# Epsilon and the squared row sums of a layer norm, moved from VectorE to GpSimd in a transformer kernel

## The diff under test

VectorE's two kinds of `veps` instruction and its `zz` instruction are gone. `power` on GpSimd does their work in front of the power itself: for the first norm two products (`ze`, then `zz`) and one addition, for the others one addition. Constants for them are filled by two more memsets at the head of GpSimd's list. `center` now waits for `mv` and not for `veps`; `spread` waits until the former `veps` of its norm has been read, the first residual of a unit until the former `zz` is made. Nearly all entries of `STEP` change too, most by one or two slots.

```diff
-    "spread": (83, 95, 175),
-    "power": (80, 106, 176),
-    "apply0": (82, 85),
+    "spread": (83, 96, 175),
+    "power": (87, 103, 176),
+    "apply0": (87, 90),
-    "stats1": (94, 94, 94, 94),
+    "stats1": (95, 95, 95, 95),
-    "token_weight": (141,),
-    "token_bias": (143,),
+    "token_weight": (138,),
+    "token_bias": (161,),
...
+            gp.memset(eps[:, :], EPS).then_inc(filled, 1)
+            gp.memset(eps4[:, :], EPS / 4).then_inc(filled, 1)
...
             def power(k, n):
+                if k == 0:
+                    gp.wait_ge(res_ready, n * NT)
+                    nc.gpsimd.tensor_tensor(ze[:, :], res[:, :, E], eps4[:, :], ALU.mult).then_inc(ze_ready, 1)
+                    gp.wait_ge(ze_ready, n)
+                    nc.gpsimd.tensor_tensor(zz[:, :], ze[:, :], res[:, :, E], ALU.mult).then_inc(zz_ready, 1)
+                    gp.wait_ge(zz_ready, n)
+                gp.wait_ge(mv_ready[k], n)
+                nc.gpsimd.tensor_tensor(veps[:, k, :], mv[:, k, :, 1], (eps if k else zz)[:, :], ALU.add).then_inc(veps_ready[k], 1)
                 gp.wait_ge(veps_ready[k], n)
                 nc.gpsimd.tensor_tensor(rstd[:, k, :], veps[:, k, :], nhalf[:, :], ALU.pow).then_inc(rstd_ready[k], 1)
...
             def center(dst, src, k, t):
-                gp.wait_ge(veps_ready[k], t + 1)
+                gp.wait_ge(mv_ready[k], t + 1)
...
-            def spread(k, n, plus):
+            def spread(k, n):
                 dve.wait_ge(bn_ready[k], n * NT)
+                wait_later(dve, veps_ready[k], n - 1)
                 for i in range(NT):
                     ins = nc.vector.bn_aggr(mv[:, k, i, :], bn[:, k, i, :])
                 ins.then_inc(mv_ready[k], 1)
-                dve.wait_ge(mv_ready[k], n)
-                if plus is None:
-                    nc.vector.tensor_scalar(veps[:, k, :], mv[:, k, :, 1], EPS, None, ALU.add).then_inc(veps_ready[k], 1)
-                else:
-                    nc.vector.tensor_tensor(veps[:, k, :], mv[:, k, :, 1], plus, ALU.add).then_inc(veps_ready[k], 1)
...
-                    nc.vector.scalar_tensor_tensor(zz[:, :], res[:, :, E], EPS / 4, res[:, :, E], ALU.mult, ALU.mult) \
-                        .then_inc(zz_ready, 1)
-                    dve.wait_ge(zz_ready, t + 1)
-                    spread(0, t + 1, zz[:, :])
+                    spread(0, t + 1)
```

More of the change, by code:

```diff
@@ new lines @@
+    "relative": (35, 56, 73, 78),
+    "attend": (40, 59, 76, 81),
+    "residual": (40, 64, 76, 82),
+    "stats0": (72, 76, 83, 83),
+    "spread": (83, 96, 175),
+    "power": (87, 103, 176),
+    "apply0": (87, 90),
+    "norm1_weight": (92,),
+    "norm1_bias": (92,),
+    "stats1": (95, 95, 95, 95),
+    "apply1": (103, 111),
+    "norm2_turn": (143,),
+    "norm2_out": (141,),
+    "token_weight": (138,),
+    "token_bias": (161,),
+    "up": (147, 150, 154, 158),
+    "relu": (146, 150, 153, 157),
@@ L68 @@
     "down": (163, 165, 170, 172),
     "add": (172,),
[L70 to L72 removed]
+    "stats2": (173, 174, 174, 175),
+    "apply2": (175, 177),
+    "norm3_turn": (189,),
     "norm3_out": (189,),
[L74 to L80, removed]
+    "norm3_weight": (179,),
+    "norm3_bias": (180,),
@@ L81 @@
+    "project": (194, 198),
+    "queries": (194,),
+    "keys": (199,),
+    "split_q": (224, 226, 227, 230),
+    "split_k": (207, 207, 217, 229),
     "last_weight": (185,),
[L82 to L85, removed]
+    "last_bias": (187,),
+    "last_add": (199,),
+    "last_stats": (194,),
+    "last_spread": (197,),
     "last_power": (202,),
-    "last_apply": (203,),
-    "last_turn": (205,),
+    "last_apply": (205,),
+    "last_turn": (204,),
@@ L105 @@
[L105 to L109, removed]
+    "first_stats": (3, 3, 3, 5),
+    "first_spread": (11,),
+    "first_power": (10,),
+    "first_apply": (11, 36),
+    "first_turn": (46,),
+    "first_out": (44,),
@@ new lines @@
+    "first_token": (40,),
+    "first_project": (50, 56),
+    "first_queries": (50,),
+    "first_keys": (54,),
+    "first_split_q": (51, 55, 60, 65),
+    "first_split_k": (53, 56, 60, 70),
+    "head_high": (39, 39, 39, 39, 39, 39, 40, 40),
+    "head_low": (40, 47, 51, 56, 58, 61, 61, 68),
+    "head_first": (64, 64, 68, 68, 68, 78, 78, 86),
+    "head_silu": (63, 67, 67, 68, 70, 70, 84, 85),
+    "head_gate": (67, 69, 69, 71, 73, 80, 85, 90),
+    "head_square": (76, 80, 85, 89, 93, 97, 109, 115, 116, 127, 127, 138, 140, 158, 175, 179),
@@ L686, in _ @@
                 wait_later(dve, first_ready, b)
-                spread(3, b + 1, None)
+                spread(3, b + 1)
                 dve.wait_ge(rstd_ready[3], b + 1)
@@ L800, in _ @@
                     wait_later(dve, centered[1], t)
-                    spread(1, t + 1, None)
+                    spread(1, t + 1)
                 for t in due("add", 0, g, j):
@@ L814, in _ @@
                     wait_later(dve, centered[2], t)
-                    spread(2, t + 1, None)
+                    spread(2, t + 1)
                 for t in due("queries", 0, g, j):
@@ L834, in _ @@
                 for t in due("last_spread", 0, g, j):
-                    spread(3, B + OUTER[t] + 1, None)
+                    spread(3, B + OUTER[t] + 1)
                 for n in range(2 * CH):
```

49 lines of the change are left out of this document (15 added, 34 removed).

## What the kernel has to compute

```python
def _ln(x, w, b):
    m = jnp.mean(x, axis=-1, keepdims=True)
    v = jnp.mean(jnp.square(x - m), axis=-1, keepdims=True)
    return (x - m) * jax.lax.rsqrt(v + EPS) * w + b          # EPS = 1e-5
def layer(h, p):
    ...
    scores = jnp.einsum('blhd,bmhd->bhlm', q, k) * inv_sqrt_d
    w_avg = jax.nn.softmax(scores, axis=-1).mean(axis=1)     # mean over the heads
    new_w = jax.nn.softmax(CSCALE * w_avg + rel[None], axis=-1)
    sa = jnp.einsum('blm,bme->ble', new_w, h)
    h1 = _ln(h + sa, l1w, l1b)
    h2 = _ln(h1, l2w, l2b)
    ff = jax.nn.relu(h2 @ w1.T + b1_) @ w2.T + b2_
    return (_ln(h2 + ff, l3w, l3b), None)
x = x + layers(_layernorm(x));  x = x + ffn(_layernorm(x))
```

## Baseline

| what | value |
|---|---|
| median of 3 runs | 2704.5 us |
| profiled execution, its span | 2701.24 us, 2699.4 us |
| granted TensorE clock, mean | 0.994 of full speed |
| instructions | 88896 |
| PE row of the 40 slices | 6899999999999999999999999999999999988999 |
| DVE row | 6999999999999999999999999999999999963333 |
| ACT row | 5999999999999999999999999999999999972222 |
| POOL row | 3567765565555655655656556555566555544000 |
| chain that ended last, by engine | ACT 35%, DVE 35%, PE 19%, issue 9% |

### One profiled run, no edit

The page is one execution under the profiler, slowest core; times in us unless marked ns, Lnnn a source line. Parts: engine busy times, 40 slices in busy tenths (PEclk is TensorE's granted clock), DMA queues, the critical chain, the costliest instruction groups (busy, mean ns, idle before and its releaser), DMA issues.

```text
span 2699.4 us, 88896 instructions
## 1 busy us (share of the span) xinstructions
PE 2533.7 (94%) x35336; PEld 1213.7 (45%) x35336; DVE 2452.7 (91%) x5616; ACT 2437.3 (90%) x6799; POOL 1432.4 (53%) x1564
## 2 busy tenths in 40 slices
PE   6899999999999999999999999999999999988999
PEld 1344444444444444444444444444444443446777
DVE  6999999999999999999999999999999999963333
ACT  5999999999999999999999999999999999972222
POOL 3567765565555655655656556555566555544000
PEclk8999999999999999999999999999999999999999
DMA  4222212211122112121121122111211211100000
GB/s 130 66 67 72 81 60 65 68 53 56 54 69 64 48 50 68 53 72 54 53 64 46 52 84 69 55 55 53 64 60 53 69 44 55 50 14 17 16 16 24
DMA packets 98913, 152.86 MB, mean 57 GB/s; under 512 B 17857, under 2 KB 81089, under 8 KB 88897
## 3 DMA queue, kind: packets, MB, share of 16 engines
q1 hardware_dynamic: 97936, 146.26, 17.4%
q10 hardware_dynamic: 560, 0.92, 0.1%
HBM read 92.58 MB, written 41.94 MB: 50 GB/s over the span
## 4 chain that ended last, share of the span: by engine, by line
ACT 35%; DVE 35%; PE 19%; issue 9%; POOL 0%; SPq 0%; DMA 0%; POOLq 0%; ACTq 0%; DVEq 0%
ACT ex L883 31%; DVE negmax L706 25%; PE m L1022 4%; PE mean L1110 3%; PE sc L1110 3%; PE mean L1033 3%; DVE pt L717 2%; PE sc L1015 2%; DVE bn L667 2%; ACT ew L889 2%; ACT relu L934 1%; DVE mv L658 1%; DVE veps L662 1%; PE m L1041 1%; PE m L1122 1%
## 5 line engine op out<-in xcount | busy, mean ns | idle before, releaser
L883 ACT ACTIVATE ex<-sc,negmax 128x512 f32<-128x512 f32 x3072 | 2131.2, 824 | 21.7 <-DVE negmax L706 19.9
L706 DVE TENSOR_REDUCE negmax<-sc 128x1 f32<-128x512 f32 x3072 | 1926.2, 676 | 37.3 <-PE sc L1015 22.8
L1015 PE MATMUL sc<-kb,qb 96*32 96x512 bf16 x12288 | 1060.4, 385 | 107.1 <-ACT ex L883 91.1
L883 ACT ACTIVATION_READ_ACCUMULATOR ex<-sc,negmax 128x1 f32 x3072 | 1058.6, 345 | 0.0
L1033 PE MATMUL mean<-ex,rw 128*32 128x512 f32 x6144 | 803.3, 593 | 7.5 <-ACT ew L889 7.5
L1015 PEld LDWEIGHTS sc<-kb,qb 96*32 96x32 bf16 x12288 | 331.6, 94 | 978.8 <-ACT ex L883 826.9
L525 POOL TENSOR_TENSOR rw<-sel_sb,zinv 128x256 f32<-128x256 f32 x384 | 236.0, 615 | 616.8 <-DVE zinv L712 616.7
L1033 PEld LDWEIGHTS mean<-ex,rw 128*32 128x32 f32 x6144 | 199.4, 110 | 157.0 <-issue 80.0
L1022 PE MATMUL m<-hc,pt 128*32 128x129 f32 x6144 | 205.9, 274 | 6.7 <-DVE pt L717 3.5
L1022 PE MATMUL m<-h2t,w_sb 128*32 128x512 f32 x1536 | 204.8, 597 | 5.4 <-ACT relu L934 2.7
L497 POOL TENSOR_TENSOR rstd<-veps,nhalf 128x4 f32<-128x4 f32 x160 | 163.0, 1019 | 78.1 <-DVE veps L664 54.7
(11 more groups left out here) (111 smaller groups left out, 2450.1 us busy)
## 6 DMA issues: line engine op xcount, KB each, us to landing
kb<-qk_split SPq DMA_DIRECT2D x288, 128.0 KB
qb<-qk_split SPq DMA_DIRECT2D x568, 64.0 KB
qk_split<-kp SPq DMA_DIRECT2D x144, 128.0 KB, 1.8
qk_split<-qp SPq DMA_DIRECT2D x141, 128.0 KB, 1.8
hc<-hs SPq DMA_DIRECT2D x48, 256.0 KB, 2.7
xin<-x SPq DMA_DIRECT2D x16, 256.0 KB, 2.7
fh_raw<-fh SPq DMA_DIRECT2D x2, 1024.0 KB, 5.2
y_kept<-xin SPq DMA_DIRECT2D x8, 256.0 KB, 2.0
```

Source lines behind the costliest of these rows:

```text
L706: nc.vector.tensor_reduce(negmax[:, s % RT:s % RT + 1], sc[s % NS][:, :], AX, ALU.max, negate=True) \
L883: nc.scalar.activation(ex[:, s % ET, :], sc[s % NS][:, :], ACT.Exp, bias=negmax[:, c:c + 1], accum_out=zsum[:, c:c + 1]).then_inc(exp_read ...
L1015: ins = nc.tensor.matmul(sc[s % NS][h * QS:h * QS + QS, :], qb[t % 2][:, h % 2, g, h // 2, r:r + QS], kb[t % 2][:, g, h // 2, :], start=Tr ...
```

## Measured

New time over old: 0.9936, so faster.

The changed kernel took 2687.71 us (median of four runs, 2684.72 to 2687.83); the kernel before, in four runs beside it, 2704.35. The ratio is 0.9936, 95% interval [0.9923, 0.9949]: 16.6 us faster, against 13.5 forecast. The profiled execution took 2684.72 us (span 2682.9) where before's took 2701.24, so the two traces differ by 16.5 us and can be set against each other.

What follows compares the result with a forecast made beforehand. ACT was taken to set the pace, idling 0.31 us a unit at the third norm. Loop -12.6, first units -1.0 and start +0.3 gave -13.3 us, from 2704.5 to 2691 us; 8-in-10 range 2683 to 2705 us.

Steps and rivals of the forecast that it cites:

- the third norm's 0.07 us: DVE's veps at the third norm: 0.07 us a unit saved, counted as lying ahead of ACT's wait.
- The late chain: Rival at POOL's first norm: small operations above 0.66 us delay PE's head sums; 2738 us, or about 2720; chance 0.11.
- One of the signs: POOL's first norm: its power would start no later behind its statistics than before the change.
- The loop's term: Units 6 to 39 fall from 49.11 to 48.74 us each, 12.6 us gained in all.
- The floor of 48.74: Least time of a loop unit with ACT's work unchanged, 48.74 us, taken from unit 42 where ACT never stands.
- The stretching: Second norm's veps on DVE, lengthened beside POOL's cast: 13.4 us over 34 units, 0.39 a unit, all expected to go.
- the second norm's 0.48 us: DVE time from the second norm's veps to the next row maximum, 0.48 us a unit, holding the largest term.
- the first norm's 0.30: DVE time saved at the first norm: 0.18 us for zz, 0.12 us for veps and its wait.
- the new table at zero: Reordered steps: no gain counted; a rival had them take the gain back, 2701 to 2705 us, chance 0.16.
- The edges: Parts around the middle loop: units 0 to 5 gain 1.0 us of ACT's 3.19 lost; the start costs 0.3.
- POOL's first power: At the start, POOL's two added memsets and one addition make it 0.3 us later.
- The end part: Mixed part and head norms from 2389.6 us on: taken as 0, within a few us either way.

Runs made afterwards that it cites:

- e3: Kernel before with only the second norm's addition of epsilon moved to GpSimd; 2694.80 us, ratio 0.9970.
- e13: Kernel before with the second and third norms' additions on GpSimd and the last of the third norm's statistics one slot later; 2694.38 us, ratio 0.9964.
- e9: Changed kernel's code with the step table of before, except the last of the third norm's statistics one slot later; 2690.17 us, ratio 0.9946 to before.
- e10_min: Kernel before with the second norm's addition on GpSimd and the last of the third norm's statistics one slot later; 2703.73 us, ratio 0.9998.
- e2_move: Changed kernel with the step table of before, so the change's code alone; 2691.05 us, ratio 0.9955 to before.
- e1_table: Kernel before with all of the new step table, zz and all additions still on VectorE; 2705.30 us, ratio 1.0008.
- e4_longer: Kernel before with one split_q entry moved, putting a 1.16 us GpSimd subtraction where a 0.61 us cast stood; 2735.67 us, ratio 1.0117.
- e11_relu: Changed kernel with the last of the four relu operations of every unit but the last moved from ScalarE to VectorE; 2739.52 us, ratio 1.0130.
- e7_pad2: Changed kernel with two more unused GpSimd powers ahead of the first norm's addition in every unit; 2739.27 us, ratio 1.0130 to before.
- e12_relu2: Changed kernel with the last relu operation moved from ScalarE to VectorE in every second unit; 2713.58 us, ratio 1.0036.
- e6_pad1: Changed kernel with one more unused GpSimd power ahead of the first norm's addition in every unit; 2693.60 us, ratio 0.9956 to before.

## Looking back

### Why the prediction was right, and where its sizes were off

Adding the parts one after another gives this (profiled executions, us, each column against the one to its left):

| stretch | forecast | measured | norm 2 (e3) | + norm 3 and entry (e13) | + norm 1, product, k = 3 (e9) | + rest of the table (after) |
|---|---|---|---|---|---|---|
| 6-39 | -12.6 | -10.0 | -6.06 | -2.59 | -1.34 | -0.02 |
| start, 0-5 | -0.7 | -2.5 | | | | |
| 0-5 alone | -1.0 | -2.4 | -0.15 | -0.20 | -1.78 | -0.24 |
| 40-47 | 0 | -1.7 | +0.11 | -0.21 | -1.20 | -0.38 |
| after the last exp | 0 | -2.3 | +1.78 | -0.65 | -1.61 | -1.86 |

**The mechanism held.** ACT set the pace, its one idle time in a unit stood at the third norm, DVE's relief took it away, and POOL's additions went into time in which POOL waited. One place was read wrongly: the prediction counts the third norm's 0.07 us as lying ahead of ACT's wait, but that `veps` starts at 1051.58 and the waiting exponential at 1051.29. It is the third norm's statistics that stand ahead of the wait, which is why a table entry for one of them mattered. The total came within 3.2 us of the sum in part by luck, since two errors stood against each other: the loop gave 2.6 us less than forecast, the parts around it 5.8 us more. The late chain, the slower rival, is real and sets in between 1.1 and 2.2 us of delay, where 1.13 was put, but for that it needs operations of 0.66 us, and they take 0.20 (0.25 was assumed). One of the signs did not come: the first norm's power starts 0.80 us behind the start of its combination (1022.45 to 1023.25), where it was 0.66, and the room behind it took that. On DVE the same additions and the product took 0.15 to 0.17 us where nothing held them, so POOL is the slower engine for them, and it does not matter, since only DVE's list had no room. The Trainium skill (GPSIMD Engine Reference, section 4.1 Engine selection) puts elementwise additions and products on VectorE, because GpSimd is about twice as slow with two inputs; at four columns the rows show 0.20 against 0.16, a quarter more and not twice, and the kernel is faster with the slower engine.

**The loop's term was too large by 2.6 us.** The floor of 48.74 came from unit 42, which has 704 matmuls for 716 and 48.74 us of ACT's work; unit 20 has 48.80. ACT's instructions in unit 42 are not those of unit 20, either: a `fh_hi` of the head stands in place of `h3t`. 34 x 0.06 = 2.0 us were too much; the rest is two units, 17 and 28, in which ACT still stands idle for 0.32 and 0.18 us. And ACT did wait in unit 42: its exponential at 2111.01 begins 0.04 us behind its maximum and 0.89 us behind the exponential before it, where 0.66 is usual, and no idle time is on record. So neither 48.74 nor 48.80 is shown to be a floor.

**The stretching was put too high.** It was to be the largest term, taken out as such. In the order of the table above it is: the second norm's 0.48 us are worth 0.19 a unit, the third norm's 0.07 (0.20 with the wait on the combination, by e10_min and e13_two) with one table entry 0.09, the first norm's 0.30 only 0.04. The last figure says little by itself, since only 0.04 was left by then; but in e2_move, where 0.13 was left, the first norm's operations gave nothing either. So DVE's time counts by where in its list it stands. The prices also hang on the order of the steps: from e1_table the same code gives 12.7 us without any stretching. The first norm's operations alone were not run. The prediction left the new table at zero. It is worth nothing alone, but without it the move gives only 6.0 of the loop's 10.0 us (e2_move), and one entry of it gives the other 4.0 (e9_stats).

**The edges were put too low.** The first six units gave 2.4 us instead of 1.0: ACT stood for 3.19 us there, and 1.02 are left. The units 40 to 47 gave 1.7, mostly in the units 40, 45, 46 and 47 (0.3 to 0.4 us each), which the earlier trace rows did not show because unit 42 has no loss. By the table both come with the first norm's operations and those of the prepared norms (k = 3), not separated further. At the start POOL's first power did move by 0.25 us, where 0.3 was forecast (8.18 against 7.93 in the earlier trace rows), yet the first exponential came 0.14 us sooner.

**The end part** gave 2.3 us, from 0 forecast within a few us either way. Its mixed stretch went from 108.40 us to 106.10; PE's busy time fell by 0.93 us and its idle time by 1.37. The clock does not explain it: its mean is 0.97 of full speed in both. Before's execution alone has a stretch of lower clock at the head's start; before, then after, three us there (granted clock third from the end):

```profile
2389.30:2392.30 3.00, 2.98 (x5) 1.45 (x6) 0.79 (x7) 0.42 (x2) 2.82 (x4) 0.66 0.29 99
```
```profile
2375.00:2378.00 3.00, 2.87 (x7) 1.44 (x8) 1.07 (x5) 1.28 (x2) 2.76 (x3) 1.00 0.35 123
```

But after's execution has more of it some 100 us later, behind a wait of PE for POOL that both have. The matmuls there, before's, then after's, take 0.80 us longer in after:

```profile
2491.22 0.65 PE L971 MATMUL m<-id_sb,xh 128*128 128x128 f32 x4 [3.58 <-POOL xh L649]
2492.66 5.44 PE L1122 MATMUL m<-qf,ex 128*128 128x128 f32 x32 [0.78 <-ACT hs L917]
```
```profile
2473.78 1.11 PE L976 MATMUL m<-id_sb,xh 128*128 128x128 f32 x4 [3.74 <-POOL xh L660]
2475.68 5.78 PE L1127 MATMUL m<-qf,ex 128*128 128x128 f32 x32 [0.78 <-ACT hs L922]
```

The experiments' end parts lie between 308.03 and 312.15 us without a pattern by edit, and executions of one kernel differ by some 3 us (after took 2684.72 in one and 2687.61 to 2687.83 in three). So which step brings the 2.3 us, and whether any does, stays open. The same holds for the small steps in the table's row of the end part.

### What to carry to other kernels

Where one engine sets the pace and a second runs just ahead of it, look for the place at which the lead is smallest, and weigh each instruction of the second engine by whether it stands ahead of that place in the same bunch. Here a microsecond there counted for 0.4 to 0.5 when it was taken out (0.19 of 0.48, 0.09 of 0.20) and for 0.9 when it was added (0.43 of 0.46); others counted for 0.1 or nothing. Do not take the floor of a stretch from a shorter neighbour with other instructions, nor from busy time alone: a wait can hide in the recorded time of the instruction before it. A start right behind the end of what releases it, and later than usual behind the start before it, gives such a wait away. Small operations go well to an engine that waits, if the order behind them has more room than they take, and that room can be read from the row that waits next.

### What the runs showed of the hardware that was not expected

In the kernels whose units ran late TensorE's granted clock fell in the middle of the full loop: in 15 of the units 6 to 39 of e4_longer, 12 of e11_relu, 8 of e7_pad2 and 4 of e12_relu2 the mean granted clock was 0.97. In before, after, e1_table, e6_pad1 and e10_min it was 1.00 in all 34. The busy times of e4_longer by stretch, two neighbouring units and three us within the second:

```profile
879.25:928.77 49.52, 46.71 (x716) 21.35 (x712) 48.81 (x112) 48.97 (x140) 28.27 (x31) 1.00 0.18 55
928.77:979.53 50.76, 47.91 (x716) 21.66 (x712) 49.04 (x112) 49.32 (x140) 28.69 (x32) 0.97 0.17 53
966.00:969.00 3.00, 2.38 (x16) 0.53 (x16) 3.00 (x7) 3.00 (x10) 2.71 (x3) 0.65 0.02 5
```

and PE in these three us:

```profile
966.44 0.40 PE L1015 MATMUL sc<-kb,qb 96*32 96x512 bf16 x4 [0.78 <-ACT ex L883]
967.02 1.94 PE L1033 MATMUL mean<-ex,rw 128*32 128x512 f32 x8 [0.18 <-ACT ew L889]
```

PE had stood for 0.78 us, and then eight head sums took 1.94 us that take 1.03 at full clock: the lower of the two levels, 1.2 GHz. The unit is 1.24 us longer than its neighbour. The wait by itself is not enough to bring the lower clock: 33 of the 34 units of e4_longer have it at the same place (unit 35 has 0.45 us), and 18 of them kept the full clock. In the 15 others the clock fell within 1.5 us behind it. Why one unit loses the clock and the next, with the same list of instructions, keeps it was not settled.
